# Selective-scan layer: the scan's carry column by DMA, and the output projection's residual added by VectorE

## What was changed

The carry column of each scan is written to s_Hcar by a DMA from SBUF to SBUF, on the sync queue, with four slots (semaphores), in place of a copy on ScalarE. In the output projection, the copy of x into PSUM ahead of the matmuls and the copy back into x, both on ScalarE, are replaced by matmuls that start from zero and one addition on VectorE into x.

```diff
+    sl_car = [p.slot("car%d" % i) for i in range(4)]
...
                 def em_car(jj):
                     h2 = jj % 2
                     idx = NST * js[jj] + n
-                    p.add("scalar", (lambda h2=h2, idx=idx: (lambda e: e.copy(
-                        s_Hcar[:, idx:idx + 1], s_h[h2][:, TC - 1:TC])))(),
-                        reads=[b_h[h2]], writes=[b_Hcar])
+                    dma(s_Hcar[:, idx:idx + 1], s_h[h2][:, TC - 1:TC],
+                        [b_h[h2]], [b_Hcar], sl_car[jj])
...
                     ps, bp = rot()
-                    p.add("scalar", (lambda f=f, ps=ps, q=q: (lambda e: e.copy(
-                        ps[:, 0:TC], s_x[q][:, TC * f:TC * (f + 1)])))(),
-                        reads=[b_x[q][f]], writes=[bp])
                     for kk, k in enumerate(js):
                         p.add("tensor", (lambda k=k, ps=ps, w=w, kk=kk, syg=syg: (lambda e: e.matmul(
                             ps[:, 0:TC], s_wo2[w][:, 128 * kk:128 * (kk + 1)],
                             syg[:, TC * k:TC * (k + 1)],
-                            start=False, stop=(kk == JB - 1),
-                            skip_group_check=True)))(),
+                            start=(kk == 0), stop=(kk == JB - 1))))(),
                             reads=[b_wo2[w], byg[k]], writes=[bp])
-                    p.add("scalar", (lambda f=f, ps=ps, q=q: (lambda e: e.copy(
-                        s_x[q][:, TC * f:TC * (f + 1)], ps[:, 0:TC])))(),
-                        reads=[bp], writes=[b_x[q][f]])
+                    p.add("vector", (lambda f=f, ps=ps, q=q: (lambda e: e.tensor_add(
+                        s_x[q][:, TC * f:TC * (f + 1)], s_x[q][:, TC * f:TC * (f + 1)],
+                        ps[:, 0:TC])))(),
+                        reads=[b_x[q][f], bp], writes=[b_x[q][f]])
```

## What the kernel has to compute

```python
x = x + attn_a(layernorm(x))     # linear recurrence, 128 states
x = x + ffn(layernorm(x))        # ternary weight, 1024 x 1024
x = x + attn_b(layernorm(x))     # selective scan, below
x = x + ffn(layernorm(x))

# attn_b
x_branch, z_branch = split(x @ W_in, 2)
x_conv = silu(causal_conv4(x_branch) + conv_b)
dt_low, Bm, Cm = split(x_conv @ W_x)
dt = sigmoid(dt_low @ W_dt + b_dt) * (DT_MAX - DT_MIN) + DT_MIN
def step(h, inp):                # h: (batch, 2048, 16)
    dt_t, B_t, C_t, x_t = inp
    h = exp(dt_t[:, :, None] * A[None]) * h + (dt_t * x_t)[:, :, None] * B_t[:, None, :]
    return h, sum(h * C_t[:, None, :], axis=-1)
y = (scan(step) + x_conv * D_param) * silu(z_branch)
return y @ W_out
```

## Where the time went without the edit

| | |
|---|---|
| time, median of 3 runs | 9591.94 us (9587.11 to 9601.59) |
| the profiled execution's own time | 9589.91 us |
| its span on the slowest core | 9588.2 us |
| VectorE (DVE) busy | 7243.0 us, 76% |
| TensorE (PE) busy | 3721.5 us, 39% |
| ScalarE (ACT) busy | 2803.2 us, 29% |
| carry copies on ScalarE | 2048, 389.3 us busy |
| DMA, mean over the span | 53 GB/s |

### Profiler output for the unedited kernel

One profiled execution on the slowest core, in us unless ns is written; L12 is line 12 of the kernel. 1 busy time (PEld: TensorE's weight loads), 2 busy tenths in 40 slices (PEclk: granted clock), 3 DMA queues, 4 the chain that ended last, 5 costly groups with the idle time before them and its releaser, 6 DMA issues.

```text
span 9588.2 us, 57774 instructions; the slowest of 8 cores (9566.9 to 9588.2 us)
## 1 busy us (share of the span) xinstructions
PE 3721.5 (39%) x6786; PEld 759.7 (8%) x6786; DVE 7243.0 (76%) x10042; ACT 2803.2 (29%) x5881; POOL 0.2 (0%) x4
## 2 busy tenths in 40 slices
PE   1553334622254333633335433454334532251114
PEld 0110000100011000100001000010000100010000
DVE  2348995689947899388984799657996689958995
ACT  0122332233322333223332233322332233322332
POOL 0000000000000000000000000000000000000000
PEclk9665555555555555655555555555555555555555
DMA  4212221122211222112111112112221112111111
GB/s 167 85 39 53 56 54 41 51 50 53 53 50 40 53 54 57 47 40 56 51 49 48 44 52 58 44 44 53 52 53 41 52 47 53 53 41 53 51 51 42
DMA packets 727973, 510.28 MB, mean 53 GB/s; under 512 B 558963, under 2 KB 578676, under 8 KB 725492
## 3 DMA queue, kind: packets, MB, share of 16 engines
q1 hardware_dynamic: 727604, 506.60, 20.7%
HBM read 472.39 MB, written 34.08 MB: 53 GB/s over the span
## 4 chain that ended last, share of the span: by engine, by line
DVE 40%; issue 25%; PE 24%; ACT 6%; DMA 5%; DVEq 1%; SPq 0%; ACTq 0%
DVE s_h L774 16%; DVE s_zt L786 7%; DVE s_y L794 5%; DVE s_u L761 4%; PE ps_dt L490 3%; PE ps_xd L490 2%; PE ps_b L598 2%; PE ps_m L433 2%; PE ps_a L598 2%; DVE s_h L769 2%; PE ps_q L437 2%; PE ps_a L864 2%; PE ps_b L864 2%; PE ps_a L615 1%; DMA s_tst<-x 1%
## 5 line engine op out<-in xcount | busy, mean ns | idle before, releaser
L774 DVE TENSOR_TENSOR_SCAN s_h<-s_da,s_Hcar,s_u 128x512 f32<-128x512 f32 x1792 | 2290.3, 1278 | 368.7 <-ACT s_Hcar L801 315.4
L755 ACT ACTIVATE s_da<-s_dt,s_Aneg 128x512 f32<-128x512 f32 x2048 | 1416.8, 716 | 1772.2 <-DVE s_h L774 1493.1
L761 DVE TENSOR_TENSOR s_u<-s_v,s_Bbc 128x512 f32<-128x512 f32 x2048 | 1363.2, 686 | 148.1 <-DMA s_Bbc<-bcr 92.9
L786 DVE TENSOR_TENSOR s_zt<-s_h,s_Cbc 128x512 f32<-128x512 f32 x1920 | 1292.4, 673 | 46.5 <-DVE s_y L794 0.9
L794 DVE TENSOR_TENSOR s_y<-s_y,s_zt 128x512 f32<-128x512 f32 x1920 | 1272.8, 684 | 0.0
L801 ACT COPY s_Hcar<-s_h 128x1 f32<-128x1 f32 x2048 | 389.3, 190 | 1996.3 <-DVE s_h L774 1803.1
L864 PE MATMUL ps_a<-s_yg,s_wo 128*128 128x512 bf16 x512 | 293.4, 573 | 860.2 <-ACT ps_a L860 761.7
L864 PE MATMUL ps_b<-s_yg,s_wo 128*128 128x512 bf16 x512 | 294.2, 575 | 803.5 <-ACT ps_b L860 731.2
L706 PE MATMUL ps_m<-s_xln,s_win 128*128 128x512 bf16 x192 | 112.2, 584 | 1038.6 <-DMA s_win<-wint 1013.5
L441 DVE COPY s_mrow<-ps_m 1x512 f32<-1x512 f32 x32 | 21.7, 678 | 532.4 <-PE ps_m L433 532.4
L490 PE MATMUL ps_xd<-s_xln,s_wfp 128*128 128x512 bf16 x512 | 300.9, 588 | 226.9 <-DVE s_xln L471 132.6
(11 more groups left out here) (138 smaller groups left out, 4076.6 us busy)
## 6 DMA issues: line engine op xcount, KB each, us to landing
s_Bbc<-bcr SPq DMA_DIRECT2D x512, 256.0 KB, 4.0
s_Cbc<-bcr SPq DMA_DIRECT2D x512, 256.0 KB, 3.4
s_wfp<-wft SPq DMA_DIRECT2D x128, 256.0 KB, 3.1
s_wfp<-wint SPq DMA_DIRECT2D x128, 256.0 KB, 3.9
s_win<-wint SPq DMA_DIRECT2D x128, 256.0 KB, 3.9
s_wo<-woutt SPq DMA_DIRECT2D x256, 128.0 KB, 3.1
s_xc<-Win SPq DMA_DIRECT2D x8, 2048.0 KB, 10.5
s_tst<-x SPq DMA_DIRECT2D x32, 512.0 KB, 3.4
```

The lines of the kernel that those rows point to most:

```text
L755: p.add("scalar", (lambda jj=jj, idx=idx: (lambda e: e.activation(s_da[jj % 2][:, :], s_dt[jj][:, :], AF.Exp, scale=s_Aneg[:, idx:idx + 1] ...
L761: p.add("vector", (lambda jj=jj, np2=np2: (lambda e: e.tensor_mul(s_u[jj % 2][:, :], s_v[jj][:, :], s_Bbc[np2][:, :])))(), reads=[b_v[jj], ...
L774: p.add("vector", (lambda jj=jj, h2=h2, idx=idx: (lambda e: e.tensor_tensor_scan(s_h[h2][:, :], s_da[jj % 2][:, :], s_u[jj % 2][:, :], s_H ...
L786: p.add("vector", (lambda jj=jj, h2=h2, np2=np2: (lambda e: e.tensor_mul(s_zt[h2][:, :], s_h[h2][:, :], s_Cbc[np2][:, :])))(), reads=[b_h[ ...
```

## Expected

VectorE was taken to bound the scan. From 9,592 us, plus 3,530 of stalls, less 600 overlapped and 315 of copy waits, plus 177 of additions: 12,384, rounded to 12,400 us; 8 in 10 between 11,500 and 13,400.

## Measured

The edit cost 24.3% of the run time.

The changed kernel takes 11925.31 us (median of 8, 11903.53 to 11949.59) against 9592.16 us: a ratio of 1.2433, interval [1.2419, 1.2447], 2,333 us slower.

What follows compares the result with a forecast made beforehand.

Steps and rivals of the forecast that it cites:

- Scans that wait for a carry: In each step, scans 2 and 3 each stall about 0.9 us until an earlier carry's DMA lands.
- the prediction's other side: Carries land within the 1.2 us of VectorE work and loads stay early: 9,454 us; chance of faster 0.02.
- The load behind the carries: The next step's s_Bbc load, queued behind carry 3, starts late and stalls VectorE about 5.1 us a step.
- A sixth of the stalls (600 us) hidden by background work: In steps with background work, idle time and other VectorE work overlap part of the stalls: 600 us taken off.
- The prediction's terms for the carry: Stalls of 3,530 us over 512 steps, less 600 us overlapped and 315 us of carry-copy waits: 2,615 us.
- The additions: In the output projection, 256 VectorE additions of about 0.69 us replace ScalarE pairs: some 177 us, mostly inside new stalls.
- The 315 us that scans waited for the carry copies: VectorE's scans no longer wait for the ScalarE carry copy: 315 us saved.

## Looking back

### Why the prediction was right in direction and range, and 475 us too high

The cause of the measured loss is the carry DMA: with it alone the kernel took 11,975 us against 9,589, a loss of 2,386 us, while the other half of the change alone gained 277 us (9,312). In steps without background work the DMA costs through what waits for it or stands behind it, not by itself. With four scan tiles, carries tracked for each of the four groups, and the B, C and output-weight loads ahead of the carries in the queue, the same 2,048 carry DMAs ran in quiet steps (those with neither an addition nor background work) of 12.3 us, the time of a step before the change, and the kernel took 9,958 us. The 645 us that this is above the kernel with the additions alone lie in steps with background work. By the trace the loads of that work still stand behind carries there; no run tested it.

The four carries of a step are called 0 to 3 here.

- **Scans that wait for a carry: right.** The prediction gave 0.9 us before each of two scans a step; the trace has 0.69 and 0.78. A carry lands 1.65 us after its issue in the quiet step that was read, and only 1.2 us of VectorE work lies in between, so the prediction's other side, in which carries land in time (9,454 us), fell. With a scan tile and a tracked buffer for each group both waits went, and the kernel took 10,527 us. The tracking is what makes the scans wait: in the first chunk, whose scans read no carry, the changed kernel's quiet steps have no such wait and take 13.7 us on average, against 17.4 in the other chunks. The Trainium skill, on the page "DMA: Bandwidth & Descriptors", section "Anatomy of one DMA — SWDGE (gpsimd) path", puts about 2.0 us of setup and completion on a DMA that GpSimd issues, whatever its size. No run here issues one there; from the sync queue a carry of 0.5 KB landed in a median of 1.6 us.

- **The load behind the carries: right in mechanism, too large by 2.1 us a step; this term failed.** The prediction let the load of B start 4.2 us after the last scan, which fits two carries at its 2.1 us each, and lose 5.1 us (4.2 + 4.0 - 3.2 gives 5.0). It started 2.5 us after (3039.33 against 3036.84) and lost 3.0. The load needs carry 3 to be issued, and that needs only carry 2 to land; the prediction counted carry 3's landing too. So a quiet step lost 4.7 us and not 6.9. With the loads of the next state issued ahead of the carries it lost about 1.5 us, and the kernel took 11,176. The same section of that page says that DMA engines wait on no semaphore: the wait is made on the issuing sequencer, before dispatch. The trace agrees: carry 3 is issued 0.1 us after carry 2 has landed (3038.77 against 3038.70), and the B load behind it in the queue 0.6 us later.

- **A sixth of the stalls (600 us) hidden by background work: wrong in the end.** 512 steps at 4.7 us are 2,406 us, and the carry DMA alone cost 2,386. Background did hide the stalls in states 1 to 6 of a chunk's first block, where a step grew by 0.1 to 0.7 us with the carry DMA alone, and in state 1 of the other blocks (0.5 us). But the first step of blocks 2 to 4 grew by about 10 us, their third by about 7.5, and the last step of the first and the last block by 12 to 13, which nearly cancelled it.

- **The near hit is in part luck.** The prediction's terms for the carry were 2,615 us (3,530 - 600 - 315), 229 more than measured. The load was charged too much, and the 600 us taken off were not there: errors of opposite signs. With 3.0 us in place of 5.1 its own sum would have given about 11,310 us, 613 too low.

- **The additions: wrong in sign.** The prediction charged 177 us, though it saw most of them inside the new stalls. By themselves they gained 277: a step with an addition grew by 0.6 us, but TensorE no longer waited 1,493 us for ScalarE's prefill, the copy of x into PSUM (761.7 + 731.2), nor ScalarE 820 us for TensorE ahead of its copy back, with carries and background work queued behind it. The step at state 1 of blocks 2 to 4 fell from 20.7 to 14.0 us. That these waits made the gain is read from the traces, and which of the two copies mattered was not tried separately. Next to the carry DMA the additions gained only 50 us (11,975 to 11,925): the load of the output weights then stood behind the second carry, and VectorE waited 769 us for TensorE.

- **The 315 us that scans waited for the carry copies: partly right.** That wait went, but the scans' wait for the exponentials of ScalarE rose from 48.6 to 185.1 us. Half of it also went where the copies stayed: with the additions alone it fell from 315.4 to 152.1 us.

The total, 12,384 before rounding against 11,925, is 459 us high: 229 from the carry's terms and 227 from the additions (177 + 50), with 3 from the two medians of before, 9,592 and 9,589.

### What to carry to other kernels

A small store that waits for compute, put on the in-order queue that also prefetches, costs more than its landing: every load behind it in program order starts only when that compute is done. Here a quiet step lost 3.0 us through the load behind the stores and 1.5 us through the stores' own landings. Before moving a copy to a DMA, write down the queue's order and, for each load behind the new entry, compare its new issue time plus its landing with the work that is left; count landing only where something waits for landing. Sharing one tracked buffer between independent columns cost nothing in a quiet step while a write took 0.2 us on ScalarE; it held up two scans a step when 1.9 to 2.0 us passed from a scan's end to the release of the next one that waited.

### What the runs showed that was not expected

Taking two 0.59 us copies off ScalarE, which was 29% busy, and putting one 0.67 us addition on VectorE, which was 76% busy and bounded the scan, made the kernel 2.9% faster. The waits that went were ScalarE's and TensorE's for each other (820 and 1,493 us), which the busy shares do not show. In their place came smaller ones: TensorE waited 521 us for the output weights, and VectorE 205 us for TensorE.

The queue's packets took only 18.3% of the 16 DMA engines' time, and yet order and waits around it were the limit: 1,832 us came back (11,925 to 10,094) with scan buffers, tracking and order changed, and with all 2,048 carry DMAs kept.
